# One gathered tile in sixteen groups fetched by SyncE instead of GpSimd, in a two-layer graph network

**Trace summary.** The page is one execution under the profiler, slowest core; times in us unless marked ns, Lnnn a source line. Parts: engine busy times, 40 slices in busy tenths (PEclk is TensorE's granted clock), DMA queues, the critical chain, the costliest instruction groups (busy, mean ns, idle before and its releaser), DMA issues.

```text
span 4089.4 us, 52822 instructions
## 1 busy us (share of the span) xinstructions
PE 3038.6 (74%) x13496; PEld 2345.6 (57%) x13597; DVE 2242.8 (55%) x4481; ACT 782.8 (19%) x1498; POOL 3023.2 (74%) x3229
## 2 busy tenths in 40 slices
PE   6888888888888888889866666666666666666666
PEld 5666666666667666767644444444544444444444
DVE  5433333434343443434466666676776777777777
ACT  2222222222222222222420000010110111111211
POOL 7777777777777777777467777777777777777775
PEclk9999999999999999999987777878787877877777
DMA  5555555555555555555365555555555555555554
GB/s 180 159 160 157 156 153 161 164 159 160 154 166 161 160 162 158 166 155 163 106 172 160 161 158 158 158 163 158 164 161 162 162 163 162 163 165 164 161 164 122
DMA packets 321267, 650.03 MB, mean 159 GB/s; under 512 B 149823, under 2 KB 170537, under 8 KB 321225
## 3 DMA queue, kind: packets, MB, share of 16 engines
q0 software_dynamic: 150272, 413.00, 35.5%
q1 hardware_dynamic: 164681, 230.37, 17.9%
q10 hardware_dynamic: 6272, 6.19, 0.5%
HBM read 636.22 MB, written 13.08 MB: 159 GB/s over the span
## 4 chain that ended last, share of the span: by engine, by line
PE 25%; POOL 20%; issue 16%; DMA 15%; DVEq 11%; DVE 8%; ACT 3%; ACTq 1%; SPq 0%; POOLq 0%
POOL rows L407 20%; PE psum L966 8%; PE psum L977 8%; DMA rows<-z_tab,idx 8%; DMA rows<-in_x,idx 7%; DVEq L831 5%; DVE rows L1104 3%; PE psum L667 2%; PE psum L963 2%; DVEq L827 1%; PE psum L986 1%; DVEq L1120 1%; PE psum L1005 1%; DVE hot_t L822 1%; ACT agg_sb L1054 1%
## 5 line engine op out<-in xcount | busy, mean ns | idle before, releaser
L407 POOL DMA_INDIRECT rows<-in_x,idx x1568 | 1489.6, 950 | 494.3 <-issue 444.7
L407 POOL DMA_INDIRECT rows<-z_tab,idx x1568 | 1497.7, 955 | 479.6 <-issue 447.2
L1104 DVE TENSOR_TENSOR rows<-rows,psum 128x1024 f32<-128x1024 f32 x392 | 478.8, 1221 | 1170.6 <-DMA rows<-in_x,idx 824.9
L667 PE MATMUL psum<-rows,onehot 128*128 128x260 f32 x3136 | 1053.5, 509 | 41.3 <-issue 41.2
L667 PEld LDWEIGHTS psum<-rows,onehot 128*128 128x128 f32 x3136 | 801.4, 262 | 225.0 <-issue 49.6
L966 PE MATMUL psum<-weights,edge_room 128*128 128x256 f32 x3136 | 812.1, 382 | 15.3 <-issue 10.3
L977 PE MATMUL psum<-rows,onehot 128*128 128x256 f32 x3136 | 755.4, 385 | 0.0
L1050 ACT ACTIVATE rows<-rows 128x1024 f32<-128x1024 f32 x392 | 414.3, 1057 | 1464.3 <-DVE rows L1104 1464.3
L966 PEld LDWEIGHTS psum<-weights,edge_room 128*128 128x128 f32 x3136 | 601.7, 192 | 157.8 <-issue 4.7
L977 PEld LDWEIGHTS psum<-rows,onehot 128*128 128x128 f32 x3136 | 588.7, 193 | 73.8
L901 DVE TENSOR_TENSOR rows<-rows,psum 128x1024 f32<-128x1024 f32 x392 | 461.1, 1217 | 77.1 <-ACT psum L761 77.1
(11 more groups left out here) (155 smaller groups left out, 1656.5 us busy)
## 6 DMA issues: line engine op xcount, KB each, us to landing
dst_t<-in_dst_jp SPq DMA_DIRECT2D x197, 512.0 KB
edge_room<-in_edge_t SPq DMA_DIRECT2D x196, 512.0 KB, 3.9
rows<-in_x,idx POOLq DMA_INDIRECT x1568, 2.8
rows<-z_tab,idx POOLq DMA_INDIRECT x1568
z_tab<-edge_room SPq DMA_DIRECT2D x14, 455.0 KB, 6.3
idx<-in_src_idx SPq DMA_DIRECT2D x392, 4.0 KB, 1.6
dst_t<-in_x_t SPq DMA_DIRECT2D x14, 448.0 KB, 5.8
rows<-in_x_t SPq DMA_DIRECT2D x14, 448.0 KB, 5.3
```

The lines of the kernel that those rows point to most:

```text
L407: nc.gpsimd.indirect_dma_start(rows[0:count, u, j, 0:width], None, table, bass.IndirectOffsetOnAxis(ap=idx[0:count, u, j:j + 1], axis=0)). ...
L667: last = pe.matmul(agg_ps[0:WIN, 0:width], onehot[:, hot, j, :], rows[:, u, j, 0:width], start=(j == 0), stop=(j == J - 1))
L1104: dve.tensor_tensor(half, half, psum[:, 2 * b:2 * b + 2, :].rearrange("p b (j d) -> p (b j) d", j=2), ALU.add).then_inc(added, 1)
```

**Old kernel.**

| | before |
|---|---|
| time, median of 3 | 4084.73 us |
| the profiled execution | 4091.28 us, span 4089.4 us |
| TensorE (PE) busy | 3038.6 us, 74% |
| VectorE (DVE) busy | 2242.8 us, 55% |
| ScalarE (ACT) busy | 782.8 us, 19% |
| GpSimd (POOL) busy | 3023.2 us, 74% |
| software DMA queue (POOL's gathers) | 150,272 packets, 413.00 MB, 35.5% |
| SP's DMA queue (q1) | 164,681 packets, 230.37 MB, 17.9% |

**Task.**

```python
# layer 0
e = edge_attr @ W_edge + b_edge                    # 200000 x 128 @ 128 x 256
msg = relu(x[src] + e)
agg = segment_sum(msg, dst)
h = relu(((1 + eps) * x + agg) @ W1 + b1) @ W2 + b2
h = relu(batchnorm(h) * gamma + beta)
x = layernorm(x + h)
# layer 1: attention with 4 heads of 64
z = x @ W;  es = z . a_src;  ed = z . a_dst
e = leaky_relu(es[src] + ed[dst])
alpha = softmax of e over the edges of one dst
x = layernorm(x + segment_sum(alpha * z[src], dst))
```

**Patch.** In each fourth round (3, 7, ... 47) the last tile of the last buffer (`rows[.., RING-1, J-1]`) is no longer gathered by POOL: 12 tiles in each layer. Such a tile holds 72 edges in place of 128, and the padding of the last group goes there (672 of 704 places). In every round SP reads 18 row numbers from SBUF into registers and issues 18 DMAs of one row each, from `x` or `z_tab` to a table in DRAM. Every fourth round it then moves 72 such rows into the ring by one DMA, after the same wait for a free buffer that POOL makes. VectorE waits for that DMA as well in the last buffer of every round. POOL's loop body has four rounds (127 gathers) and runs 12 times; before it had one round (32 gathers) and a peeled last round. The tensor `w1x` moves into the room of `hot_t`.

```diff
+FAR_EVERY = 4
+FAR_TILES = (ROUNDS - 1) // FAR_EVERY
+FAR_PART = -(-(EDGES - (GROUPS * J - FAR_TILES) * P) // (FAR_TILES * FAR_EVERY))
+FAR_ROWS = FAR_EVERY * FAR_PART
...
+        far_tabs = [dram(f"far_tab{n}", (ROUNDS * FAR_PART + FAR_ROWS, width)) for n, width in ((0, D), (1, ROW))]
...
-        w1x = sb("w1x", [P, HALF, D])
+        far_at = sb("far_at", [1, FAR_PART], I32)
...
+        def gathered(u, i):
+
+            if u < RING - 1:
+                return 16 * J * i
+            return 16 * ((J - 1) * i + (((FAR_EVERY - 1) * i + FAR_EVERY - 1) >> (FAR_EVERY.bit_length() - 1)))
+
+        def wait_far(eng, L, i):
+            eng.wait_ge(L.far_put, 16 * ((i + 1) >> (FAR_EVERY.bit_length() - 1)) + 16)
...
+            def fetch(self, i, u):
+
+                sp, tab = self.sp, far_tabs[self.layer]
+                table, width = (t["x"], D) if self.layer == 0 else (z_tab, ROW)
+                if u == 0:
+                    sp.wait_ge(self.L.far_at_in, 16 * i + 16)
+                    sp.sem_inc(passed, 1)
+                    sp.load(self.at, far_at[0:1, :])
+                    self.stage(i + 1)
+                for n in range(u * FAR_PART // RING, (u + 1) * FAR_PART // RING):
+                    row = sp.snap(self.at[n], min_val=0, max_val=NODES - 1)
+                    to = i * FAR_PART + FAR_ROWS + n
+                    out = tab[to:to + 1, :] if isinstance(i, int) else tab[bass.ds(to, 1), :]
+                    sp.dma_start(out, table[bass.ds(row, 1), 0:width]).then_inc(self.L.far_in, 16)
+
+            def put(self, i, free, count):
+
+                sp, tab = self.sp, far_tabs[self.layer]
+                width = D if self.layer == 0 else ROW
+                with sp.If(i % FAR_EVERY == 0):
+                    sp.wait_ge(free, count)
+                    sp.sem_inc(passed, 1)
+                    sp.wait_ge(self.L.far_in, 16 * FAR_PART * i)
+                    sp.sem_inc(passed, 1)
+                    sp.dma_start(rows[0:FAR_ROWS, RING - 1, J - 1, 0:width],
+                                 tab[bass.ds(i * FAR_PART, FAR_ROWS), :]).then_inc(self.L.far_put, 16)
...
+        def near_and_far(pool, body):
+
+            with pool.Fori(0, FAR_TILES) as m:
+                for n in range(1, FAR_EVERY + 1):
+                    for u in range(RING):
+                        i = m * FAR_EVERY + n
+                        body(i, u, i * RING + u, J - 1 if n == FAR_EVERY - 1 and u == RING - 1 else J)
...
             def body(i, u, g):
-                if first_round(i):
-                    return
-                sp.wait_ge(layer0.rows_in[u], 16 * J * i)
-                sp.dma_start(idx[:, u, :], t["src_idx"][g]).then_inc(layer0.idx_in[u], 16)
-                sp.wait_ge(half_done, 2 * (g - RING) + 2)
-                sp.dma_start(edge_in[:, u, :], t["edge_t"][g]).then_inc(layer0.edge_in[u], 16)
+                if not first_round(i):
+                    sp.wait_ge(layer0.rows_in[u], gathered(u, i))
+                    sp.dma_start(idx[:, u, :], t["src_idx"][g]).then_inc(layer0.idx_in[u], 16)
+                    if u == 0:
+                        far.put(i, half_done, 2 * (g - RING) + 3)
+                    sp.wait_ge(half_done, 2 * (g - RING) + 2)
+                    sp.dma_start(edge_in[:, u, :], t["edge_t"][g]).then_inc(layer0.edge_in[u], 16)
+                far.fetch(i, u)
...
-                gather(layer0, t["x"], D, u, filled(g))
-            rounds(pool, body, begun=True, peeled=1)
+                gather(layer0, t["x"], D, u, tiles)
+            near_and_far(pool, body)
...
             def body(i, u, g):
-                dve.wait_ge(layer0.rows_in[u], 16 * J * (i + 1))
+                dve.wait_ge(layer0.rows_in[u], gathered(u, i + 1))
                 add_edges(i, u, g, 0)
                 make_onehot(u, g)
                 if not (first_round(i) and g < 3):
                     add_window((u - 3) % RING, g - 3, 2 * g + 1)
+                if u == RING - 1:
+                    wait_far(dve, layer0, i)
                 add_edges(i, u, g, 1)
```

More of the change, by code:

```diff
@@ L158, in build @@
         att = hot_t[:, :].bitcast(F32).rearrange("p (a n) -> p a n", a=2)
+        w1x = hot_t[:, :].bitcast(F32).rearrange("p (k n) -> p k n", k=HALF)
         bias_rest = early[:, 36 * D:38 * D].rearrange("p (a n) -> p a n", a=2)
@@ L260, in __init__ @@
                 self.dst_in = [s(f"dst_in_{u}_") for u in range(2)] if n else []
+                self.far_at_in, self.far_in, self.far_put = s("far_at_in"), s("far_in"), s("far_put")
         layer0, layer1 = Layer(0), Layer(1)
@@ L294, in build, with rounds @@
         block = ctx.enter_context(nc.Block())
-        def rounds(eng, body, finish_nodes=None, ends=0, begun=False, peeled=0):
+        def rounds(eng, body, finish_nodes=None, ends=0, begun=False):
             def until(lo, hi):
@@ L317, in rounds @@
             if finish_nodes is None:
[L318 to L321, removed]
-                return
+                return until(0, ROUNDS - 1)
             chunks = eng.value_load(node_ends[0:1, ends, CHUNKS + 1:CHUNKS + 2], min_val=0, max_val=CHUNKS - 1)
@@ L340, in last_nodes @@
             finish_nodes(CHUNKS - 1, GROUPS)
-        def filled(g):
-            return -(-(EDGES - (GROUPS - 1) * GROUP) // J) if isinstance(g, int) and g == GROUPS - 1 else P
         def last_outputs(eng, first_part, rest, last, c0):
@@ L351, in last_outputs, with __init__, stage, end @@
             last(CHUNKS - 1)
+        def gathered(u, i):
[4 more added lines that the diff above has]
+            eng.wait_ge(L.far_put, 16 * ((i + 1) >> (FAR_EVERY.bit_length() - 1)) + 16)
+        class FarRows:
+            def __init__(self, sp, L, layer):
+                self.sp, self.L, self.layer = sp, L, layer
+                self.at = [sp.alloc_register(f"far_row{layer}_{n}") for n in range(FAR_PART)]
+                sp.sem_inc(L.far_put, 16)
+                self.stage(0)
+            def stage(self, i):
+                line = t["far_idx"][i:i + 1, :] if isinstance(i, int) else t["far_idx"][bass.ds(i, 1), :]
+                self.sp.dma_start(far_at[:, :], line).then_inc(self.L.far_at_in, 16)
+            def fetch(self, i, u):
[21 more added lines that the diff above has]
+                                 tab[bass.ds(i * FAR_PART, FAR_ROWS), :]).then_inc(self.L.far_put, 16)
+            def end(self):
+                self.sp.wait_ge(self.L.far_at_in, 16 * (ROUNDS + 1))
+                self.sp.wait_ge(self.L.far_in, 16 * FAR_PART * ROUNDS)
+                self.sp.wait_ge(self.L.far_put, 16 * (FAR_TILES + 1))
@@ L380, in body @@
                     return
-                if not first_round(i):
+                if fast and not first_round(i):
+                    sp.wait_ge(L.rows_in[u], gathered(u, i))
+                elif not first_round(i):
                     sp.wait_ge(L.rows_in[u], 16 * J * (i + again))
@@ L384, in body @@
                     sp.dma_start(idx[:, u, :], t["src_idx"][g]).then_inc(L.idx_in[u], 16)
+                if fast and u == 0 and not first_round(i):
+                    far.put(i, L.group_done, g - RING)
                 if layer == 0:
@@ L393, in body @@
                     sp.dma_start(expo[:, u, :], expo_tab[g]).then_inc(L.edge_in[u], 16)
+            if fast:
+                far = FarRows(sp, L, 1)
             rounds(sp, body)
@@ L398, in pass_loads @@
                 load_ends(ROUNDS, 0, GROUPS)
+                far.end()
             if layer == 1:
@@ L403, in pass_loads, with gather @@
                 sp.dma_start(t["out"][lo + 3 * SUB:NODES, :], out_c[0:TAIL - 3 * SUB, 3, :]).then_inc(f_out, 16)
-        def gather(L, table, width, u, count=P):
-            for j in range(J):
+        def gather(L, table, width, u, tiles=J):
+            for j in range(tiles):
                 nc.gpsimd.indirect_dma_start(
-                    rows[0:count, u, j, 0:width], None, table,
-                    bass.IndirectOffsetOnAxis(ap=idx[0:count, u, j:j + 1], axis=0)).then_inc(L.rows_in[u], 16)
+                    rows[:, u, j, 0:width], None, table,
+                    bass.IndirectOffsetOnAxis(ap=idx[:, u, j:j + 1], axis=0)).then_inc(L.rows_in[u], 16)
+        def near_and_far(pool, body):
[4 more added lines that the diff above has]
+                        body(i, u, i * RING + u, J - 1 if n == FAR_EVERY - 1 and u == RING - 1 else J)
         def pass_gathers(pool, L, layer, begun=False):
@@ L413, in pass_gathers, with body @@
             again = int(layer == 1 and not begun)
-            def body(i, u, g):
+            def body(i, u, g, tiles=J):
                 if not first_round(i):
@@ L421, in body @@
                     pool.sem_inc(passed, 1)
-                gather(L, table, width, u, filled(g))
-            rounds(pool, body, begun=begun, peeled=1)
+                gather(L, table, width, u, tiles)
+            if layer == 1 and begun:
+                near_and_far(pool, body)
+            else:
```

(42 more changed lines are left out.)

**Predicted.** The prediction took POOL's gathers to bound both passes: 30.3 us less for those left out, 0.8 us back for fuller last gathers, perhaps a microsecond or two spared, 29 to 31 us less in sum; 4055 us expected, 8 in 10 between 4048 and 4072.

**After the run.** The edit hardly moved the run time (+0.11%).

The changed kernel takes 4089.92 us (median of 40 runs, 4083.82 to 4096.05), the kernel before 4085.29 us (median of 40, 4082.76 to 4090.50). The ratio is 1.0011 with a 95% interval of 1.0007 to 1.0016: no gain, and a loss that is real but under 0.2%. The forecast was 30 us less.

A forecast was written before the change was run, and what follows sets the result against it.

The forecast's parts named there:

- POOL sets the pace of both passes, and a gather left out is worth its pitch of 1.26 us: POOL, both passes: 12 gathers fewer per layer at 1.265 and 1.261 us each, 30.3 us less.
- SP has room for the one-row copies: SP's queue: 18 short DMAs a round at 0.333 us, 6 of a round's 40 us, fit into its waiting time.
- the way to be slower that was named as the strongest: SP's copies over 2 us each delay loads: near 4,440 us, milder 4,094; slower by over 0.2% had chance 0.08.
- The last group's gathers take 128 rows in place of 40 for 0.05 us each, 0.8 us in all: POOL, last group: 16 gathers go from 0.90 to 0.95 us each, so 0.8 us come back.
- The longer loop body leaves the pitch as it is: POOL's loop: pitch between gathers unchanged, perhaps a microsecond or two spared at the loop's turns.

**Why the prediction was wrong.**

The prediction was 30 us less and the change brought 5 us more. The main cause: the last group's 16 gathers went from 40 to 128 rows, and with that all the others became longer, by 11 ns in layer 0 and 4 ns in layer 1 in the median. This change alone cost 22.8 us. Point by point, what held and what failed:

**POOL sets the pace of both passes, and a gather left out is worth its pitch of 1.26 us: right.** With the main cause taken away (the changed kernel with the last group's gathers of 40 rows again) the two passes over the edges were 19.1 and 13.8 us shorter than before, 32.9 together, where 24 gathers of 1.265 and 1.261 us make 30.3.

**SP has room for the one-row copies: right in the main, though each was dearer than thought.** They were taken at 0.333 us, the duration of SP's index DMAs, and took 0.54 us from `x` and 0.82 us from `z_tab`. The copies alone, added to the kernel before, gave 4097.20 us against 4096.63, a ratio of 1.0004 (0.9994 to 1.0013); and taking them out of the changed kernel left its gathers long (960 ns) and shortened the stretch between the layers by 3.4 us, which is told below. So the way to be slower that was named as the strongest, an SP that falls behind, didn't come about.

**The last group's gathers take 128 rows in place of 40 for 0.05 us each, 0.8 us in all: this step failed, and it is the main cause.** In the kernel before, with this alone changed, 16 gathers of 3136 went from 40 to 128 rows and the kernel took 4110.57 us against 4087.78, 22.8 us more. It isn't these 16 that take the time: the median gather of layer 0 went from 946 to 957 ns and that of layer 1 from 953 to 957. Put back into the changed kernel, the 40-row gathers brought it to 4071.74 us, 16 us under the kernel before (it then leaves out the last group's other rows, so this shows the cause and isn't a version to use). In the changed kernel's own trace the longer gathers come to 18.0 + 6.9 = 24.9 us. The step priced the instructions that changed, and not what their change did to the others. The trace of the kernel before gave no warning: all but the last 16 gathers were at 0.95 us, and the profile of one kernel can't show what that rests on.

**The longer loop body leaves the pitch as it is: nothing here contradicts it, but it wasn't isolated.** The kernel before with a four-round loop had 128-row gathers in the last group as well, and cost 22.5 us; that change of rows alone costs 22.8 us, with the old loop. Its gathers were at 960 ns, and at 957 with the old loop and the new order of the edges beside it; the changed kernel has the four-round loop and 957, so these 3 ns aren't the loop's alone, and no run tells whose they are.

**Nothing was said of the order of the edges: the second cause, missing from the sum.** The 672 places left free in the 12 tiles push later edges back. Worked out from the destinations, the 13th node chunk was complete in the 189th group and now is in the 190th, and with that its first product, and the second one of the chunk before it, move from ahead of the last round to behind it, where no gathers hide them. Before they ran at 1949.5 us, 36 us ahead of POOL's last gather's end; after, at 1987.8 us, 3 us behind it, with 5.2 us of idle time of TensorE after them. From POOL's last gather of layer 0 to the first of layer 1 it took 112.2 us in place of 100.9. The new order of the edges with full gathers and nothing else of the change had 110.8 us there, while the kernels with full gathers and the old order had 102.2, 101.2 and 100.7 us. So 9 to 10 us of the 11.3 go with the order of the edges. What is left seems to go with SP's copies, by single traces: the idle time of TensorE behind these products was 5.2 us in the changed kernel and 4.9 us with its 40-row gathers back, but 2.7 us in the changed kernel without the copies (and the stretch 108.8 us) and 2.2 us with the new order and no copies. In the traces with 5.2, 4.9 and 2.7 us a transfer of 16,384 bytes on the queue that the profile calls instruction (q8) falls into this idle time, starts 2.7, 2.0 and 0.2 us into it, and each time ends 1.5 us before TensorE goes on; where the idle time is 2.2 us there is none. That looks like TensorE waiting for its own instructions, fetched later beside the copies, but no run tested it.

**The sum as it came out,** from the two traces: -15.2 - 15.1 for the gathers left out, +24.9 for longer gathers, +11.3 between the layers, -4.4 for idle times and the rest, about +1.6 us of span. Over 40 runs each it is +4.6 us: the execution traced before was 6.0 us over its kernel's median, the one traced after 3.0 us.

**What stays open.** Why gathers of another row count shorten all the others isn't settled. The runs narrow it: a 40-row gather must be executed, for in branches that aren't taken it does nothing (4110.57 us against 4086.93); 120 rows do as well as 40 (4088.11 us), with the same number of packets as 128 rows; and the second and third gather of an execution are already short, 0.94 to 0.95 us against 0.96, though the first gather of another count is issued only at the end of layer 0. Something that lasts from one execution to the next would fit this, such as a position in a buffer that every gather moves on; no run showed it, and a difference in how the executed part of the program is laid out isn't ruled out. In layer 1 the effect is small and less sure: with SP's copies alone in the kernel before, its gathers were at 957 ns in spite of the 40-row ones. The Trainium skill, page "DMA: Bandwidth & Descriptors", section "SWDGE vs HWDGE vs iDMA", says that GpSimd computes the descriptors of such DMAs and appends them to rings in SBUF; that would be such a buffer, but no run here looked at it, and the page doesn't tie a gather's duration to it.

**What to carry to other kernels.**

Where one instruction repeated thousands of times sets the pace, 10 ns on each of 3,136 are worth as much as two dozen of them: compare its median duration before and after, before looking at anything else, and keep odd instances (a shorter last one) until a run has shown that they don't matter. When an experiment must change a second thing for convenience, list it as a suspect; here it was most of what two runs measured. And moving data between tiles also moves the points at which dependent work becomes ready: check which of it falls out of the loop's end, where nothing hides it.

**What the runs showed of the hardware that was not expected.**

- An indirect gather of 128 rows x 1,024 bytes took a median of 946 to 949 ns in passes that also executed 8 gathers of 40 or of 120 rows, and 957 to 960 ns where all had 128; for rows of 1,040 bytes 953 ns and 957 to 960 ns, with one exception (957 ns beside SP's copies, though 8 gathers had 40 rows). The effect is there from the second gather of an execution.
- A gather of 40 rows takes 0.90 to 0.92 us, one of 128 rows 0.95 us: over two thirds fewer rows for 3 to 5% less time. One of 120 rows took 0.98 us, longer than one of 128.
- A copy of one row from DRAM to DRAM held SP's queue for 539 ns (1,024 bytes) and 822 ns (1,040 bytes), and made 29 packets in the mean; 1,764 of them added to the kernel before cost nothing that could be measured (ratio 1.0004, 0.9994 to 1.0013).
- Behind the 13th node chunk's first product TensorE stood idle for 2.2 us before and 5.2 us after, and for 2.7 us after without SP's copies; the timeline names nothing that ended it.
